# Where the outputs of the causal attention are divided by their sums

## The chip, the cores and the metric

The kernel runs on one NeuronCore of a Trainium2 chip. Its five engines (TensorE, VectorE, ScalarE, GpSimd, SyncE) have instruction streams of their own that meet only at semaphores. The metric is the device time of one execution in microseconds, the median of three runs.

## What is computed

A transformer block pair on x of shape (4, 2048, 256), 16 heads of 16: windowed attention, a linear layer, causal attention, the same linear layer, each on a layer norm of x and added to x. Cut to what matters here:

```python
x = x + _L0_attn_a_ref(_layernorm(x), w_qkv, w_proj, b_proj)   # keys within 32 of the query
x = x + _L0_ffn_ref(_layernorm(x), CB, SCB, bias)              # x @ CB.T * SCB / 127 + bias
x = x + _L0_attn_b_ref(_layernorm(x), Wq, Wk, Wv, Wo)          # causal, 16 heads
x = x + _L0_ffn_ref(_layernorm(x), CB, SCB, bias)

scores = jnp.where(causal_mask, m_inf, jnp.einsum('bhqd,bhkd->bhqk', q, k) * DIM_K ** (-0.5))
out = jnp.einsum('bhqk,bhkd->bhqd', jax.nn.softmax(scores), v)   # then merged and @ Wo
```

The softmax's division is the step in question: the kernel takes exp(score - maximum), multiplies by v, and divides by the sum of the exponentials later.

## The kernel before

The program is a row of stages with a barrier after each: setup, a first token stage (layer norm, q, k and v), the windowed attention, a middle token stage, the causal attention, a last token stage. What passes between stages lies in DRAM: the attention's outputs not yet divided (`attn["out"]`), the sums (`attn["sums"]`) and their inverses (`attn["inv"]`).

**Causal attention** (`attention_phase` with `windows` false). It has 16 steps (4 batches by 4 groups of 4 heads). A step has 40 units: a group `g` of 512 queries (there are 4) against a block of 128 keys, or a part of one. The work of a step is spread over slots by a planner: in slot `n`, TensorE does the jobs of unit `n % 40` of step `n // 40` (products of queries with keys for the row maxima, which VectorE reduces out of three PSUM banks), and the scores and values of the unit 20 slots back (`LEAD`). So the scores of a step run half a step behind its maxima. GpSimd splits the maxima of a group into three bf16 parts, TensorE turns them, ScalarE copies them out, and GpSimd places them as extra rows of the queries (`place`, L1082). ScalarE takes the exponentials. When the last unit of a query group is done, ScalarE copies `o_bank` to a quarter of `o_sb` (L984), where partitions 32j to 32j+15 hold the outputs of head j and partition 32j+16 the sums. `o_sb` has two halves of 1024 queries; a half is written again in the next step, after its stores are done (`out_done`).

SyncE issues in program order, and a wait holds all that is behind it. In the slot where a step's scores begin (slot 20 of the maxima) it loads Q for the step after next (L731, six transfers), and in the next slot K, once in four steps with the next batch's V ahead of it (L743). After a half of `o_sb` is copied it stores four heads' outputs (L859) and the sums (L861). Once in a step it reads the sums of the step before back as 128x64 (L852), VectorE inverts them at unit 20 (L1029), and SyncE stores them (L816) when it comes to it later.

**Last token stage** (`token_phase` with `w_qkv` None). It goes over 16 groups of 512 tokens. For each group SyncE loads the outputs (`load_at`, L316), the inverses, each repeated over the 16 rows of its head (`load_inv`, two transfers, L311) and x (`load_x`, L320), into rings of 4, 4 and 8. GpSimd multiplies outputs and inverses (`scale_a`, L463), TensorE projects (L579), VectorE adds to x (L417) and takes the statistics, ScalarE normalises, TensorE turns (L595) and applies the linear layer (L583), VectorE adds, SyncE stores (L356). The projection of group g stands in slot g+1, the linear layer of group g in slot g+4. The sums of the last step's heads come too late for the attention stage; they are read, inverted and stored at the start of this one (`last_sums`, L328, L405, L335), behind the eight x loads in SyncE's order.

## Time and profile before

| | us |
|---|---|
| median of three runs | 2787.55 (2781.47 to 2788.93) |
| the profiled execution | 2800.26 |
| its span, first to last instruction | 2798.5 |
| TensorE busy in the span | 2592.8 (93%) |
| VectorE busy | 2099.6 (75%) |
| ScalarE busy | 1747.2 (62%) |
| GpSimd busy | 720.4 (26%) |

The causal attention begins at 918 us and ends at about 2629 us of the span, some 1710 us; the last token stage takes the rest, some 170 us. In rows of the trace the engines are PE (TensorE), PEld (its weight loads), DVE (VectorE), ACT (ScalarE), POOL (GpSimd), SP (SyncE); L579 is line 579 of the kernel; SPq is a queue's issuing. A row of a timeline has its start and its length in us; `x6` merges six like instructions in a row; the bracket has the engine's idle time before it and what ended it. Times of one transfer "to landing" run from its issue to its last semaphore update.

### The profile page before, as it was taken

Reading aid. Unit: us, or ns where it says so; the run is one execution under the profiler, and the core shown is the slowest. Engines: PE = TensorE matmul, PEld = TensorE weight load, DVE = VectorE, ACT = ScalarE, POOL = GpSimd, SP = SyncE. Lnnn points to the kernel's source line nnn. Section 1 sums busy time; section 2 is a strip of 40 time slices with the busy share of each in tenths; the row PEclk is TensorE's granted clock in tenths of the full one; section 3 lists DMA queues with packets and bytes.
Section 4 is the critical chain, followed back from the end, with each engine's and each line's share of the span. In section 5 each row is a group of like instructions: output and inputs, shape, how many; then the busy total and the mean of one; then the engine's idle time right before and its main releaser. Section 6 shows DMA issues by size and latency. Waiting matters only on the chain. (4 is left out here: it accounts for less than half of the span.)

```text
span 2798.5 us, 61428 instructions
## 1 busy us (share of the span) xinstructions
PE 2592.8 (93%) x22724; PEld 1365.1 (49%) x22788; DVE 2099.6 (75%) x6645; ACT 1747.2 (62%) x2377; POOL 720.4 (26%) x1201
## 2 busy tenths in 40 slices
PE   6967889859998699999999999999999999999688
PEld 5855667648997233333333333333333333333278
DVE  5546889836664788888888888888888888888056
ACT  5944656536666166776766766766766766776433
POOL 3643555535554110110110110110110110110143
PEclk9987999989999599999999999999999999999899
DMA  7779887667745902101112102202102102000384
GB/s 235 261 232 213 249 233 201 172 175 228 227 155 181 237 5 55 47 9 55 57 31 55 51 5 55 77 11 55 51 5 55 51 5 55 6 5 11 95 253 140
DMA packets 207915, 300.85 MB, mean 108 GB/s; under 512 B 26844, under 2 KB 161280, under 8 KB 207584
## 3 DMA queue, kind: packets, MB, share of 16 engines
q1 hardware_dynamic: 205408, 292.92, 36.9%
q10 hardware_dynamic: 2208, 4.00, 0.6%
q8 instruction: 180, 2.95, 0.4%
q14 instruction: 119, 0.97, 0.1%
HBM read 192.76 MB, written 104.09 MB: 106 GB/s over the span
## 5 line engine op out<-in xcount | busy, mean ns | idle before, releaser
L1004 ACT ACTIVATE causal_probs<-causal_s_bank 128x1024 f32<-128x1024 f32 (+3 forms) x1280 | 1087.1, 894 | 457.9 <-PE causal_s_bank L895 311.0
L1059 DVE TENSOR_REDUCE causal_part<-causal_m_bank 128x1 f32<-128x512 f32 x1536 | 977.5, 684 | 128.5 <-PE causal_m_bank L948 121.6
L948 PE MATMUL causal_m_bank<-causal_KA,causal_QA 96*128 96x512 bf16 (+3 forms) x2560 | 776.7, 356 | 26.6 <-DMA causal_KA<-k_parts 18.9
L895 PE MATMUL causal_s_bank<-causal_QA,causal_KA 108*128 108x512 bf16 (+3 forms) x2560 | 705.9, 348 | 2.2 <-ACT causal_probs L1004 1.7
L925 PE MATMUL causal_o_bank<-causal_probs,causal_V 128*17 128x512 f32 (+3 forms) x5120 | 591.8, 534 | 0.4 <-ACT causal_probs L1004 0.4
L1055 DVE CUSTOM_DVE_ANT_0 causal_junk<-causal_m_bank,causal_mask_q 128x128 bf16<-128x128 f32 (+3 forms) x1024 | 446.4, 486 | 112.1 <-PE causal_m_bank L948 94.9
L948 PEld LDWEIGHTS causal_m_bank<-causal_KA,causal_QA 96*128 96x128 bf16 x2560 | 204.3, 97 | 646.4 <-DVE causal_part L1059 306.7
L1046 DVE CUSTOM_DVE_ANT_0 window_junk<-window_m_bank,window_mask_q 128x192 bf16<-128x192 f32 x1024 | 292.2, 353 | 77.9 <-PE window_m_bank L944 63.8
L895 PEld LDWEIGHTS causal_s_bank<-causal_QA,causal_KA 108*128 108x128 bf16 x2560 | 242.1, 98 | 193.4 <-ACT causal_probs L1004 24.2
L1109 POOL TENSOR_SCALAR causal_neg<-causal_top 128x16 f32<-128x16 f32 x64 | 17.1, 268 | 1233.4 <-DVE causal_top L1066 1233.4
L944 PE MATMUL window_m_bank<-window_KA,window_QA 96*128 96x192 bf16 x1024 | 160.2, 260 | 49.1 <-DMA window_KA<-k_parts 26.3
L899 PE MATMUL causal_s_bank<-causal_mask_k,ident_b 128*128 128x128 bf16 x1024 | 203.7, 220 | 0.0
L925 PEld LDWEIGHTS causal_o_bank<-causal_probs,causal_V 128*17 128x17 f32 x5120 | 84.8, 95 | 204.1 <-issue 185.9
L1004 ACT ACTIVATE window_probs<-window_s_bank 128x1024 f32<-128x1024 f32 x128 | 130.9, 1025 | 79.7 <-PE window_s_bank L890 79.6
L1082 POOL COPY causal_QA<-causal_low 12x2048 bf16<-12x2048 bf16 x64 | 120.9, 1889 | 225.9 <-ACT causal_low L993 225.9
L899 PEld LDWEIGHTS causal_s_bank<-causal_mask_k,ident_b 128*128 128x128 bf16 x1024 | 100.8, 98 | 49.7 <-issue 0.4
L1082 POOL COPY window_QA<-window_low 12x2048 bf16<-12x2048 bf16 x64 | 120.9, 1889 | 4.9 <-ACT window_low L993 0.9
L890 PEld LDWEIGHTS window_s_bank<-window_QA,window_KA 108*128 108x128 bf16 x2048 | 99.5, 100 | 39.3 <-issue 10.9
L890 PE MATMUL window_s_bank<-window_QA,window_KA 108*128 108x64 bf16 x2048 | 106.2, 196 | 8.1 <-issue 2.9
L944 PEld LDWEIGHTS window_m_bank<-window_KA,window_QA 96*128 96x128 bf16 x1024 | 68.3, 101 | 80.0 <-DVE window_part L1046 32.8
L488 POOL TENSOR_TENSOR middle_parts<-middle_R,middle_parts 128x512 bf16<-128x512 f32 x64 | 74.5, 1164 | 120.5 <-ACT middle_parts L531 116.3
L448 DVE TENSOR_TENSOR middle_R<-middle_qk_bank,middle_parts 128x512 f32<-128x512 f32 x64 | 44.1, 691 | 77.4 <-ACT middle_parts L527 77.4
(154 smaller groups left out, 3059.4 us busy)
## 6 DMA issues: line engine op xcount, KB each, us to landing
window_QA<-q_parts SPq DMA_DIRECT2D x90, 256.0 KB, 4.9
window_KA<-k_parts SPq DMA_DIRECT2D x90, 256.0 KB, 5.2
causal_QA<-q_parts SPq DMA_DIRECT2D x90, 256.0 KB, 4.4
causal_KA<-k_parts SPq DMA_DIRECT2D x90, 256.0 KB, 5.1
window_V<-values SPq DMA_DIRECT2D x32, 544.0 KB, 8.2
q_parts<-first_parts SPq DMA_DIRECT2D x32, 384.0 KB, 2.9
k_parts<-first_parts SPq DMA_DIRECT2D x32, 384.0 KB, 2.8
q_parts<-middle_parts SPq DMA_DIRECT2D x32, 384.0 KB, 2.8
```

Source lines behind the costliest of these rows:

```text
L488: pool.tensor_tensor(parts[:, n_qk % RING, 2, :], R[:, n_qk % RING, :], parts[:, n_qk % RING, 1, :], ALU.subtract).then_inc(low_done, 1)
L890: last = pe.matmul(bank[:, n * WQ:(n + 1) * WQ], KA[0:ROWS + TOPS, buf, j, q0:q0 + P], QA[0:ROWS + TOPS, buf, j, PAD + q0:PAD + q0 + WQ], ...
L895: last = pe.matmul(bank[:, off:GW], KA[0:ROWS + TOPS, buf, j, PAD + kb * P:PAD + (kb + 1) * P], QA[0:ROWS + TOPS, buf, j, PAD + g * GW + o ...
L899: last = pe.matmul(bank[:, off:off + P], w["ident_b"][:], mask_k[:], start=False, stop=True)
L925: last = pe.matmul(o_bank[32 * j:32 * j + VW, off:GW], V[:, buf, kb, k % NG * HG + j, :], probs[:, n_pv % 2, j, off:GW], start=first, stop ...
L944: last = pe.matmul(bank[:, x * KW:(x + 1) * KW], q_tile(t + x), KA[0:ROWS, buf, j, (t + x) * P:(t + x) * P + KW], start=True, stop=True)
L948: last = pe.matmul(bank[:, h * n:(h + 1) * n], q_tile(t, j + h), KA[0:ROWS, buf, j + h, PAD + c * GW:PAD + c * GW + n], start=True, stop=True)
L1004: act.activation(probs[:, n_pv % 2, 2 * half:2 * half + 2, off:GW], s_bank[:, n_half % 2, :, off:GW], ACT.Exp, scale=score_scale).then_inc ...
L1046: ins = dve.tensor_tensor_reduce(junk[:, n_job % 2, x * KW:(x + 1) * KW], bank[:, x * KW:(x + 1) * KW], mask_q[:, v, x * KW:(x + 1) * KW], ...
L1055: ins = dve.tensor_tensor_reduce(junk[:, n_job % 2, h * n:(h + 1) * n], bank[:, h * n:(h + 1) * n], mask_q[:, GW - n:GW], 1.0, LOWEST, ALU ...
L1059: ins = dve.tensor_reduce(part[:, j, t, c:c + 1], bank[:, 0:n], AX, ALU.max)
L1082: pool.tensor_copy(QA[TOP_ROWS, n // QG % BUFS, :, PAD + n % QG * GW:PAD + (n % QG + 1) * GW], low[TOP_ROWS, n % LOWS, :].unsqueeze(1).bro ...
```

## The change

In the causal stage, and only there, the outputs are divided before they are stored. When a half of `o_sb` is copied, SyncE stores its sums, waits, reads them back as 128x32, waits for VectorE's reciprocal, stores the inverses, waits, loads them four times 16 rows wide into a new tile `inv_all` (its other rows are set to one at the start), waits for GpSimd to multiply the half of `o_sb` by it, and only then stores the outputs. Each half step has a reciprocal of its own at fixed units of VectorE's stream: unit 37 for a step's first half, unit 26 of the next step for its second. GpSimd multiplies the first half after it has placed the fourth query group's maxima, the second after the third group's of the next step. The very last half (second half of the last step) is not multiplied.

The last token stage loads no inverses and GpSimd multiplies nothing, except in groups 14 and 15, the last half's tokens, for the four heads of the last step (64 partitions by 512). TensorE's projection waits for the outputs' load alone in the other groups. The sums of that last half are read as 128x32. The windowed attention and the middle token stage stay as they were.

```diff
@@ token_phase
+                def load_last_inv(g):
+                    src = attn["inv"][LAST_HEADS, g % QG * GW:(g % QG + 1) * GW]
+                    sp.dma_start(inv[(H // KC - HG) * D:P, g % A_RING, KC - 1, :],
+                                 src.unsqueeze(1).broadcast_to([HG, D, GW])).then_inc(inv_in[g % A_RING], 16)
...
                         load_at(g)
-                        load_inv(g)
+                        if not normed:
+                            load_inv(g)
...
+                if normed:
+                    sp.wait_ge(inv_out, 16)
+                    for g in range(first_scaled, NGR):
+                        load_last_inv(g)
...
-                    if w_proj is not None and 0 <= g < NGR - A_RING:
+                    if joined and not normed and 0 <= g < NGR - A_RING:
                         sp.wait_ge(scaled, g + 1)
...
-                    if stage == "scale_a":
+                    if stage == "scale_a" and normed and g >= first_scaled:
+                        own = at[(H // KC - HG) * D:P, g % A_RING, KC - 1, :]
+                        pool.wait_ge(at_in[g % A_RING], 16 * (g // A_RING + 1))
+                        pool.wait_ge(inv_in[g % A_RING], 16)
+                        pool.wait_ge(shift_done["f"], g - 1)
+                        pool.tensor_tensor(own, own, inv[(H // KC - HG) * D:P, g % A_RING, KC - 1, :],
+                                           ALU.mult).then_inc(scaled, 1)
+                    if stage == "scale_a" and not normed:
...
-                        if stage == "project":
-                            pe.wait_ge(scaled, g + 1)
+                        if stage == "project" and g < first_scaled:
+                            pe.wait_ge(at_in[g % A_RING], 16 * (g // A_RING + 1))
+                        elif stage == "project":
+                            pe.wait_ge(scaled, g - first_scaled + 1)
@@ attention_phase
-    INVERT_AT = (2, 0) if windows else (1, U // 2)
+    HALVES_AT = [LEAD + last_unit[1] + 6, LEAD + 6]
...
+                def normalise(k, half):
+
+                    h = 2 * k + half
+                    heads, cols = slice(k * HG, (k + 1) * HG), slice(half * 2 * GW, (half + 1) * 2 * GW)
+                    sp.dma_start(scr["sums"][heads, cols], o_sb[D:P:32, half, :]).then_inc(sums_out, 16)
+                    if h == 2 * STEPS - 1:
+                        return
+                    sp.wait_ge(sums_out, 16 * (h + 1))
+                    sp.dma_start(step_sums[:, 0], scr["sums"][heads, cols].rearrange("h (x c) -> h x c", c=SW)
+                                 ).then_inc(sums_in, 16)
+                    sp.wait_ge(inverted, h + 1)
+                    sp.dma_start(scr["inv"][heads, cols].rearrange("h (x c) -> h x c", c=SW), step_sums[:, 1]
+                                 ).then_inc(inv_out, 16)
+                    sp.wait_ge(inv_out, 16 * (h + 1))
+                    if not h:
+                        sp.wait_ge(inv_all_set, 1)
+                    for j in range(HG):
+                        sp.dma_start(inv_all[32 * j:32 * j + D, :], scr["inv"][k * HG + j:k * HG + j + 1, cols].broadcast_to([D, 2 * GW])
+                                     ).then_inc(inv_all_in, 16)
+                    sp.wait_ge(normed, h + 1)
...
                             sp.wait_ge(o_copied, k * QG + g + 1)
+                            if not windows:
+                                normalise(k, g // 2)
...
+                        if not windows and u == HALVES_AT[0]:
+                            invert(2 * k)
+                        if not windows and u == HALVES_AT[1] and k:
+                            invert(2 * k - 1)
...
+                if not windows:
+                    pool.memset(inv_all[:], 1.0).then_inc(inv_all_set, 1)
...
+                def multiply(n, k, half):
+
+                    h = 2 * k + half
+                    pool.wait_ge(low_in, n + 1)
+                    pool.wait_ge(inv_all_in, 16 * HG * (h + 1))
+                    pool.tensor_tensor(o_sb[:, half, :], o_sb[:, half, :], inv_all[:], ALU.mult).then_inc(normed, 1)
...
                         place(n)
+                        if g == 3:
+                            multiply(n, k, 0)
+                        elif g == 2 and k:
+                            multiply(n, k - 1, 1)
```

## Rows read from the trace of the kernel before

**Rows 1.** Table by stretches: length, then busy time (count) by engine, clock, DMA.
```profile
2000.00:2104.00 104.00, 103.66 (x721) 37.01 (x720) 88.95 (x230) 72.50 (x88) 11.99 (x24) 1.00 0.14 37
```
**Rows 2.** The chain that ended last: start, length, what.
```profile
2663.20 10.05 DMA last_inv<-attn_inv
...
2690.69 3.71 PE last_y_bank L579 x16
...
2699.03 3.71 PE last_y_bank L579 x16
```
**Rows 3.** Timeline of TensorE in the opening of the last stage.
```profile
2642.17 6.20 PE L579 MATMUL last_y_bank<-proj_b,last_at 128*128 128x256 f32 x16 [16.33 <-POOL last_at L463]
...
2670.89 0.87 PE L583 MATMUL last_y_bank<-ffn,last_xT_f 128*128 128x256 f32 x6
2679.97 6.07 PE L579 MATMUL last_y_bank<-proj_b,last_at 128*128 128x256 f32 x16 [8.21 <-POOL last_at L463]
```
**Rows 4.** Timeline of SyncE's queue in the opening of the last stage.
```profile
2631.16 0.39 SPq L316 DMA_DIRECT2D last_at<-attn_out  x1
...
2665.26 0.60 SPq L316 DMA_DIRECT2D last_at<-attn_out  x1
```
**Rows 5.** Landing: the last x loads; then outputs loaded alone, issued at 2744.5.
```profile
L320 SPq DMA_DIRECT2D last_X<-x x2: 1642/2544/3447, 2655.9 to 2657.6; - x2
DMA to landing us min/median/max: 10.7/10.7/10.7
...
DMA to landing us min/median/max: 4.5/4.5/4.5
```
**Rows 6.** View of the inverses' tile: issues and multiplies, ns min/median/max.
```profile
L311 SPq DMA_DIRECT2D last_inv<-attn_inv x32: 572/618/3396, 2631.6 to 2735.2; - x32
L463 POOL TENSOR_TENSOR last_at<-last_at,last_inv x16: 2339/2350/2360, 2639.8 to 2765.6; 128x1024 f32<-128x1024 f32 x16
```
**Rows 7.** Timeline of SyncE's queue: one step, and V in another step.
```profile
1391.31 3.12 SPq L743 DMA_DIRECT2D causal_V<-values  x4
...
2013.61 1.70 SPq L859 DMA_DIRECT2D attn_out<-causal_o_sb  x4
...
2015.94 4.24 SPq L731 DMA_DIRECT2D causal_KA<-k_parts  x6
...
2043.75 1.72 SPq L859 DMA_DIRECT2D attn_out<-causal_o_sb  x4
```
**Rows 8.** View of the keys' tile, in the step with V: issues and landing.
```profile
L731 SPq DMA_DIRECT2D causal_KA<-k_parts x6: 573/595/901, 1394.5 to 1398.0; - x6
DMA to landing us min/median/max: 6.5/7.0/9.8
```
**Rows 9.** Timeline of VectorE in the step of rows 1.
```profile
2011.31 0.54 DVE L1029 RECIPROCAL causal_step_sums<-causal_step_sums 128x64 f32<-128x64 f32 x1
...
2025.92 2.63 DVE L1059 TENSOR_REDUCE causal_part<-causal_m_bank 128x1 f32<-128x512 f32 x4 [0.51 <-PE causal_m_bank L948]
...
2052.81 7.54 DVE L1059 TENSOR_REDUCE causal_part<-causal_m_bank 128x1 f32<-128x512 f32 x12
```
**Rows 10.** Timelines of GpSimd and of TensorE, same step.
```profile
2068.58 1.89 POOL L1082 COPY causal_QA<-causal_low 12x2048 bf16<-12x2048 bf16 x1 [3.59 <-ACT causal_low L993]
2073.63 0.27 POOL L1109 TENSOR_SCALAR causal_neg<-causal_top 128x16 f32<-128x16 f32 x1 [3.17 <-DVE causal_top L1066]
...
2077.95 0.39 PE L964 MATMUL causal_m_bank<-ident_b,causal_top_parts 128*12 128x128 bf16 x4
```
**Rows 11.** Landing: keys (last column); sums read alone (2537.9); a store alone (2774.6).
```profile
causal_KA<-k_parts SPq DMA_DIRECT2D x90, 256.0 KB, 5.1
...
DMA to landing us min/median/max: 1.6/1.6/1.6
...
DMA to landing us min/median/max: 2.9/2.9/2.9
```
**Rows 12.** View of x's tile in the last stage: ns min/median/max.
```profile
L417 DVE TENSOR_TENSOR last_X<-last_y_bank,last_X x64: 678/690/693, 2646.1 to 2793.7; 128x512 f32<-128x512 f32 x64
```

More of the change, by code:

```diff
@@ L255, in token_phase @@
             at_in = [m.sem(f"at_in{i}") for i in range(A_RING)]
-            last_sums = m.sb("last_sums", [P, 2, HG * S // P])
+            SW = HG * (S // 2 if normed else S) // P
+            last_sums = m.sb("last_sums", [P, 2, SW])
             sums_in, inverted, inv_out, scaled = (m.sem(n) for n in ("sums_in", "inverted", "inv_out", "scaled"))
@@ L280, in token_phase @@
         LAST_HEADS = slice((STEPS - 1) * HG, STEPS * HG)
+        LAST_TOKENS = slice(S // 2 if normed else 0, S)
+        first_scaled = NGR - QG // 2 if normed else 0
         def last_heads(x):
-            return x[LAST_HEADS, :].rearrange("h (x c) -> (h x) c", c=HG * S // P)
+            return x[LAST_HEADS, LAST_TOKENS].rearrange("h (x c) -> h x c", c=SW)
         def slots(stages):
@@ L467, in _ @@
                         pool.wait_ge(mv_done[k], TG * (g + 1))
+                        if normed and g >= first_scaled - 1:
+                            pool.wait_ge(scaled, min(g + 2, NGR) - first_scaled)
                         if g:
@@ L680, in attention_phase @@
         V_BUFS = 1 if windows else 2
-        OUTS = HG + 1
+        OUTS = HG + 1 if windows else HG
         V = m.sb("V", [P, V_BUFS, VT, H, VW])
@@ L700, in attention_phase @@
         junk = m.sb("junk", [P, 2, GW], BF16)
-        step_sums = m.sb("step_sums", [P, 2, HG * S // P])
+        SW = HG * (S if windows else S // 2) // P
+        step_sums = m.sb("step_sums", [P, 2, SW])
+        if not windows:
+            inv_all = m.sb("inv_all", [P, 2 * GW])
         s_bank = m.ps("s_bank", [P, 2, 2, GW])
@@ L710, in attention_phase @@
         sums_in, inverted, inv_out = m.sem("sums_in"), m.sem("inverted"), m.sem("inv_out")
+        sums_out, inv_all_set, inv_all_in, normed = (m.sem(n) for n in ("sums_out", "inv_all_set", "inv_all_in", "normed"))
         qk_in = [m.sem(f"qk_in{k}") for k in range(BUFS)]
@@ L844, in _ @@
                     for k, g in copied_in(n):
-                        if k >= 2 and g == 1:
-                            store_inverse(k - 2)
-                        if k == STEPS - 1 and g == QG - 1:
-                            store_inverse(k - 1)
-                        if k and g == 1:
-                            sp.wait_ge(out_done[1], 16 * OUTS * k)
-                            sp.dma_start(step_sums[:, 0], step_heads(scr["sums"], k - 1)).then_inc(sums_in, 16)
+                        if windows:
+                            if k >= 2 and g == 1:
+                                store_inverse(k - 2)
+                            if k == STEPS - 1 and g == QG - 1:
+                                store_inverse(k - 1)
+                            if k and g == 1:
+                                sp.wait_ge(out_done[1], 16 * OUTS * k)
+                                sp.dma_start(step_sums[:, 0], step_heads(scr["sums"], k - 1)).then_inc(sums_in, 16)
                         if g % 2:
                             sp.wait_ge(o_copied, k * QG + g + 1)
+                            if not windows:
+                                normalise(k, g // 2)
                             cols = slice((g - 1) * GW, (g + 1) * GW)
@@ L860, in _ @@
                                     o_sb[32 * j:32 * j + D, half, :]).then_inc(out_done[half], 16)
-                            sp.dma_start(scr["sums"][k * HG:(k + 1) * HG, cols],
-                                         o_sb[D:P:32, half, :]).then_inc(out_done[half], 16)
+                            if windows:
+                                sp.dma_start(scr["sums"][k * HG:(k + 1) * HG, cols],
+                                             o_sb[D:P:32, half, :]).then_inc(out_done[half], 16)
                 for i in range(2):
                     sp.wait_ge(out_done[i], 16 * OUTS * STEPS)
-                sp.wait_ge(inv_out, 16 * (STEPS - 1))
+                sp.wait_ge(inv_out, 16 * (STEPS - 1 if windows else 2 * STEPS - 1))
+                if not windows:
+                    sp.wait_ge(sums_out, 16 * 2 * STEPS)
             @block.tensor
@@ L1032, in _ @@
                     for u in range(U):
-                        if u == INVERT_AT[1] and k >= INVERT_AT[0] + 1:
-                            invert(k - INVERT_AT[0] - 1)
+                        if windows and u == 0 and k >= 3:
+                            invert(k - 3)
+                        if not windows and u == HALVES_AT[0]:
+                            invert(2 * k)
+                        if not windows and u == HALVES_AT[1] and k:
+                            invert(2 * k - 1)
                         for i in jobs_at[u]:
@@ L1068, in _ @@
                                 n_top += 1
-                for k in range(STEPS - INVERT_AT[0] - 1, STEPS - 1):
+                for k in range(STEPS - 3, STEPS - 1) if windows else ():
                     invert(k)
@@ L1073, in _ @@
             def _(pool):
+                if not windows:
+                    pool.memset(inv_all[:], 1.0).then_inc(inv_all_set, 1)
                 for X in (QA, KA):
@@ L1095, in _ @@
                     k, g = n // QG, n % QG
+                    if not windows and (g == 0 and k or g == 3 and k):
+                        pool.wait_ge(normed, 2 * k - (g == 0))
                     if windows:
@@ L1157, in program @@
         attention_phase(nc, con, w, {"qk": qk, "v": v, **attn}, "causal", False, C ** -0.5)
-        token_phase(nc, dram, con, w, None, "last", rows(x2), rows(out), attn, "proj_b", None, True, None, False, False)
+        token_phase(nc, dram, con, w, None, "last", rows(x2), rows(out), attn, "proj_b", None, True, None, False, False, normed=True)
 _INS = {"x": "L0_attn_a_x", "w_qkv": "L0_attn_a_w_qkv", "w_proj": "L0_attn_a_w_proj", "b_proj": "L0_attn_a_b_proj",
```

4 lines of the change are left out of this document (2 added, 2 removed).

## The prediction

> **What bounds the kernel now.** I read four views. First the table by stretches: in one step of the causal stage TensorE is busy 103.66 of 104 us and VectorE 88.95, while GpSimd has 11.99 us of work and the DMA engines are 14% busy [rows 1]. So this stage is set by TensorE and VectorE running in lockstep (three PSUM banks between them); whatever GpSimd or SyncE does there is free until one of the two waits for it. Second the chain that ended last: in the last token stage it runs through SyncE's queue, then 10.05 us of the load of the inverses and GpSimd's multiply, and after the fifth projection it goes round TensorE and VectorE alone, one group every 8.34 us (2690.69 to 2699.03) [rows 2]. Third the timeline of TensorE: the second layer of group 0 ends at 2671.8, then TensorE stands idle for 8.21 us, until GpSimd's multiply lets the fifth projection start at 2679.97, and the first projection had to wait 16.33 us [rows 3]. So the last stage loses its time in the opening, waiting for inverses, and there alone: a multiply that GpSimd no longer does in the steady part is worth nothing, because no GpSimd instruction is on that cycle. Fourth SyncE's queue, which shows why: sixteen half-MiB transfers (four groups of outputs, four pairs of inverses, eight of x) are queued from 2631.16, and the fifth group's outputs are asked for only at 2665.26, behind all of them and the store of the last heads' inverse [rows 4].
>
> **The last token stage.** Four of those sixteen transfers go (the inverses), and with them the multiply ahead of each of groups 0 to 13. The fifth group's outputs still stand behind a wait on SyncE, now for the stored inverse, so I work out when they land.
> The two last x loads land at 2666.6 and 2668.3, 1.7 us apart [rows 5]. Lower bound for the last x after the change: a load of outputs with nothing ahead takes 4.5 us [rows 5], so the first lands at 2635.7, and eleven more at 1.7 us give 2654.4. Upper bound: today's mean pace, 37.1 us for sixteen, gives 27.8 us for twelve, 2659.0. I take 2656, nearer the lower one, because what is removed is the kind of load that stands in the chain for 10 us. The inverse's store is queued behind it: 0 to 2.9 us (a store alone takes 2.9 [rows 11]), I take 0.5. Then two loads of the four heads are issued, 2 x 0.62 = 1.2 us [rows 6], and the outputs need 4.5 us, plus 0 to 3 for the two small loads ahead, I take 1.5. Sum: 2656 + 0.5 + 1.2 + 6.0 = 2663.7, ends 2660.1 and 2670.6.
> The engines set a floor: four cycles of 8.34 us from the first outputs, of which three still have no linear layer (four quarters of 0.87 us, 3.5), and a first projection of 6.20 for 3.71 us [rows 2, 3]: 33.4 - 10.5 + 2.5 = 25.4, so 2661.1. The fifth projection thus moves from 2679.97 to 2663.7: **16.3 us gained**, ends 9.4 and 18.9. Eleven cycles and the tail after it stay as they are. The multiply for groups 14 and 15 is half as many elements on half the partitions, 1.2 us by halving 2.35 [rows 6], on a GpSimd that has lost fourteen of 2.35; its data are asked for three cycles ahead. Nothing for it.
>
> **The causal stage: GpSimd and VectorE.** GpSimd gains 31 multiplies of 128x1024, 2.35 us each [rows 6], 73 us. The one of the first half of a step follows the copy that ends at 2068.58 + 1.89 = 2070.5 and so ends at 2072.8; GpSimd's next work starts at 2073.63, and TensorE asks for its result only at 2077.95, 4.3 us later [rows 10], of which five instructions like the one at 2073.63 need some 1.4. So there is cover of 0.8 + 2.9 = 3.7 us, and a multiply that began more than that late would stop TensorE. The other half's falls in a gap of over 30 us. Taken at 0.
> VectorE gets 31 reciprocals of 32 columns for 15 of 64 at 0.54 us [rows 9]: 31 x 0.27 = 8.4 against 8.1 us. With twice as many waits I take 1 us, ends 0 and 8.4 (all exposed, those removed not). The memset of the new tile runs once, ahead of the pads, while the stage's first loads are under way: I take 0, ends 0 and the 2.35 us of a multiply as large.
>
> **The causal stage: SyncE's queue.** This is the risk. SyncE now waits in place for every link of a half step's chain, and the next K load (and twice the next batch's V), the stores of the outputs and the other half's sums are queued behind. Times from T, when the second half's outputs of the step before are copied (2013.61) [rows 7].
> VectorE's reciprocal for that half stands ahead of its 88th job, at T + 13.6 (two reductions of 0.66 into the row of 2025.92), that of the first half ahead of the 128th, at T + 41.7 (four of 0.63 into the row of 2052.81) [rows 9]. The first is safe: store and read back, even with 5.1 us for a read behind loads and 2.9 for the store [rows 11], is T + 8. From it: reciprocal over T + 13.9, store 2.9 (16.9), four broadcast loads issued over 1.3 and landing 2.0 after the last (20.2; a small read alone takes 1.6 [rows 11]), multiply (22.6), four stores of outputs 1.7 [rows 7] (24.4). Then the K load: six issues over 4.24 us [rows 7], the last landing 5.1 after its issue [rows 11], T + 33.1. The other half's outputs are copied at T + 30.1 (2043.75); its sums queue behind K, 0.5 more, and come back 1.8 later: T + 35.5, **6.2 us before VectorE wants them**. No stall in an ordinary step.
> In two steps V comes in front of K (a third such load, in step 0, has no half step before it). From V's issue at 1391.31 to K's last landing at 1398.0 + 9.8 it is 16.5 us [rows 7, 8]: T + 40.9, sums back at T + 43.2, a stall of 1.5 us on VectorE, and with it TensorE, twice: **3 us lost**, ends 0 and 14 (transfers 5.5 us slower in all). K and V are not needed for more than a step, and the buffer that the late stores empty is written again only in the next step's same half: no cost.
>
> **The sum.** -16.3 + 1 + 3 = -12.3 us. Against the profiled run's own 2800.26 this is 2788; that run is 12.7 above the median of 2787.55, and from the median I forecast **2775.2**.
>
> **Rivals.** (1) *Not faster, but slower*: the chain from reciprocal to reciprocal takes more than the 6.2 us of cover. From there each us costs eleven ordinary steps (the last two load no K) and two V steps, 13 us. The mechanism would be the broadcast loads: the trace has only one such kind, and it stands in the chain for 10.05 us. With 8 us more, ordinary steps stall 1.8 and V steps 9.5: 20 + 19, net +24, **2811**. Against it: that load was behind megabytes of x, and these are 64 KB in an idle queue. Chance 0.14.
> (2) No stall in the V steps and the engines' floor: -18.9 + 1, **2770**. Chance 0.14.
> (3) The removal does only half of what it says, because the fifth group's load keeps its place behind the stored inverse: 2670.6, a gain of 9.4, less 1 and 5: **2784**. Chance 0.20.
> (4) GpSimd's multiply holds up VectorE while it runs: 73 us at VectorE's share of 88.95 in 104 is 62, **2837**. Against it: VectorE's 64 additions beside sixteen such multiplies all took 678 to 693 ns [rows 12]. Chance 0.02.
>
> Beside (4): the Trainium skill (SBUF — State Buffer, "SBUF: two separate sides") has VectorE and GpSimd share a port pair as an exclusive lock, for VectorE instructions with two SBUF inputs or in a two-port mode; the additions of that row have one input in PSUM, so the trace agrees without testing it, and by that rule the causal reductions from PSUM would be untouched as well.
> Beside (3): the Trainium skill (DMA: Bandwidth & Descriptors, "Why a DMA increments its semaphore by 16 and not by 1") lets a DMA run on the largest number of engines up to 16 that divides the slowest dimension on both sides; by that the four-head loads and the new sums reads would have four engines, which no row here shows directly.
>
> **How the numbers follow.** A measurement of this kernel tells about 0.3%, 8.4 us, from no change. The forecast (0.50) is beyond that in nine cases of ten; with (2), faster is 0.59. The rest of it and (3) are the same, 0.25; (1) and (4) are slower, 0.16. The range takes in (2) and (3) and the forecast with a few us of stall: 2764 to 2795, leaving out (1) and (4).
>
> **What would show it.** The fifth projection near 2664 on the old scale, less than 5 us idle before it, and cycles of 8.34 us after it: the gain. An ordinary causal step still 104 us long, with no idle time of VectorE before its reciprocals but in the two V steps: the cover. Multiplies of 2.35 us ending before GpSimd's next maxima. I am wrong if ordinary steps grow, if VectorE waits for the sums in them, or if the opening of the last stage still waits for DMA until 2670.

## The result, and the profile after

The changed kernel takes **2765.64 us** (median of 11 runs, 2762.81 to 2777.13) beside 2786.30 (11 runs, 2776.08 to 2798.03) of the kernel before on the same chips: ratio **0.9938, interval 0.9922 to 0.9954**, that is 17.3 us less (12.8 to 21.7; the two medians alone lie 20.7 us apart, the two means 17.0), more than the 0.3% that a measurement tells. Forecast were 2775.2 and a gain of 12.3, range 2764 to 2795. The execution that the profile shows took 2770.68 us, its span is 2768.9.

The spans of the two profiled executions differ by 29.6 us, but 12.4 of them lie ahead of the causal stage (its first key product stands at 929.27 before and at 916.90 after), in stages that the change leaves alone and whose length varies from run to run (in the nine experiments that key product stands between 906.2 and 922.6). So all comparisons below are made from a mark inside the stage. Worked out from the start times of instructions in each kernel's timeline (us):

| | before | after | difference |
|---|---|---|---|
| one causal step | 104.11 | 104.19 | +0.08 |
| causal stage, first key product to last value product | 1695.97 | 1697.04 | +1.07 |
| from there to the first load of the last stage | 5.92 | 6.51 | +0.59 |
| last stage: first load to fifth projection | 48.81 | 30.03 | -18.78 |
| last stage: first load to last matmul | 162.26 | 143.35 | -18.91 |
| sum | 1864.15 | 1846.90 | **-17.25** |

The sum agrees with the measured -17.3.

**The causal stage.** Table by stretches, the same step as [rows 1], then the opening of the last stage (length, busy time of PE, PEld, DVE, ACT, POOL with counts, clock, DMA share, GB/s):
```profile
2000.00:2104.00 104.00, 103.66 (x719) 36.80 (x719) 88.71 (x231) 72.15 (x89) 16.73 (x26) 1.00 0.16 41
2640.00:2660.00 20.00, 15.05 (x92) 13.54 (x91) 10.58 (x28) 6.64 (x14) 3.96 (x10) 0.83 0.57 178
```
GpSimd has 4.7 us more work in a step, two multiplies, and TensorE is as full as it was. The views of VectorE's two lines and of GpSimd's multiply (count, ns min/median/max, first and last start):
```profile
L1084 DVE RECIPROCAL causal_step_sums<-causal_step_sums x31: 342/343/346, 1001.6 to 2564.6; 128x32 f32<-128x32 f32 x31
...
L1152 POOL TENSOR_TENSOR causal_o_sb<-causal_o_sb,causal_inv_all x31: 2357/2364/2374, 1016.8 to 2578.4; 128x1024 f32<-128x1024 f32 x31
...
L1118 DVE TENSOR_REDUCE causal_part<-causal_m_bank x1536: 628/681/694, 924.6 to 2569.0; 128x1 f32<-128x512 f32 x192
```
SyncE's queue, first in a step with V (the T of the prediction is 1376.57 there), then in an ordinary step (T = 2001.72): L850 stores sums, L854 reads them back, L857 stores the inverses, L863 broadcasts them, L911 stores outputs, L771 and L759 load V and K:
```profile
1376.57 0.55 SPq L850 DMA_DIRECT2D attn_sums<-causal_o_sb  x1
...
1390.47 0.53 SPq L857 DMA_DIRECT2D attn_inv<-causal_step_sums  x1
1392.42 1.70 SPq L863 DMA_DIRECT2D causal_inv_all<-attn_inv  x4
1398.62 1.70 SPq L911 DMA_DIRECT2D attn_out<-causal_o_sb  x4
1400.43 2.60 SPq L771 DMA_DIRECT2D causal_V<-values  x4
1403.08 3.78 SPq L759 DMA_DIRECT2D causal_KA<-k_parts  x6
1407.22 0.55 SPq L850 DMA_DIRECT2D attn_sums<-causal_o_sb  x1
1414.16 0.55 SPq L854 DMA_DIRECT2D causal_step_sums<-attn_sums  x1
...
2001.72 0.55 SPq L850 DMA_DIRECT2D attn_sums<-causal_o_sb  x1
2005.24 0.57 SPq L854 DMA_DIRECT2D causal_step_sums<-attn_sums  x1
2015.62 0.53 SPq L857 DMA_DIRECT2D attn_inv<-causal_step_sums  x1
2017.57 1.70 SPq L863 DMA_DIRECT2D causal_inv_all<-attn_inv  x4
...
2025.50 3.76 SPq L759 DMA_DIRECT2D causal_KA<-k_parts  x6
2031.87 0.55 SPq L850 DMA_DIRECT2D attn_sums<-causal_o_sb  x1
2033.75 0.57 SPq L854 DMA_DIRECT2D causal_step_sums<-attn_sums  x1
```
VectorE, the reciprocal in the step with V that waits for the read back of 1414.16:
```profile
1418.36 0.34 DVE L1084 RECIPROCAL causal_step_sums<-causal_step_sums 128x32 f32<-128x32 f32 x1
```
No bracket stands behind it: VectorE did not wait. The sums of that step were back at 1416.24, 2.1 us before it; in the ordinary step they were back at 2035.83 and wanted at 2043.52, 7.7 us before. This margin, the cover of the chain, is 4.9 to 7.8 us for the first halves of ordinary steps, 2.1 and 1.9 us in the two steps with V, and over 7 us for the second halves. Nowhere in the 31 is there a wait for the sums.

GpSimd at the first half's multiply, which answers to [rows 10]:
```profile
2056.93 1.89 POOL L1143 COPY causal_QA<-causal_low 12x2048 bf16<-12x2048 bf16 x1 [3.69 <-ACT causal_low L1048]
2058.90 2.36 POOL L1152 TENSOR_TENSOR causal_o_sb<-causal_o_sb,causal_inv_all 128x1024 f32<-128x1024 f32 x1
2062.05 0.27 POOL L1179 TENSOR_SCALAR causal_neg<-causal_top 128x16 f32<-128x16 f32 x1 [0.79 <-DVE causal_top L1125]
```
It ends 0.79 us before the next maxima come, 0.8 as forecast.

**The last stage.** SyncE's queue and, below it, TensorE in the opening, the lines that answer to [rows 4] and [rows 3]:
```profile
2620.46 0.38 SPq L319 DMA_DIRECT2D last_at<-attn_out  x1
...
2625.53 9.37 SPq L323 DMA_DIRECT2D last_X<-x  x5
2634.95 1.38 SPq L345 DMA_DIRECT2D attn_inv<-last_last_sums  x1
2642.56 1.13 SPq L328 DMA_DIRECT2D last_inv<-attn_inv  x2
2643.73 2.54 SPq L319 DMA_DIRECT2D last_at<-attn_out  x4
```
```profile
2637.75 3.62 PE L604 MATMUL last_y_bank<-proj_b,last_at 128*128 128x256 f32 x16
...
2650.49 5.90 PE L604 MATMUL last_y_bank<-proj_b,last_at 128*128 128x256 f32 x16 [4.95 <-DMA last_at<-attn_out]
...
2661.04 3.69 PE L604 MATMUL last_y_bank<-proj_b,last_at 128*128 128x256 f32 x16 [0.49 <-DVE last_X L431]
...
2669.39 3.69 PE L604 MATMUL last_y_bank<-proj_b,last_at 128*128 128x256 f32 x16 [0.49 <-DVE last_X L431]
```
In the kernel before, four more loads of inverses (half a MiB for each of groups 4 and 5) stood directly ahead of the load of the fifth group's outputs:
```profile
2662.49 2.72 SPq L311 DMA_DIRECT2D last_inv<-attn_inv  x4
```
They are gone too. The sixteen half-MiB transfers of the opening have become twelve, but the wait for the stored inverse is still there: SyncE stands from 2636.33 to 2642.56, asks for the fifth group's outputs at 2643.73, and they land 6.7 us later. The fifth projection starts after 4.95 us of idle time and takes 5.90 us where the others take 3.69: the granted clock of these 20 us is 0.83, that is, part of them ran at 1.2 instead of 2.4 GHz. From the sixth projection on the cycle is 8.34 us, as in [rows 2].

So the 18.8 us up to the fifth projection are made of four parts. The last x lands 15.2 us earlier (21.8 us after the first load, not 37.0). The outputs land 6.7 us after their issue and not 12.3, which is 5.5 less. GpSimd's multiply, 2.5 us with its hand-over, is gone from this path. Against that the outputs are now asked for 1.5 us after the last x has landed, where they were asked for 2.9 us before it: 4.4 us back.

### The profile page after: what moved, and what is told of

Read it like the earlier page. It is cut to its first block and busy times, and to the rows that moved or that the text cites. A ratio compares the mean times of both kernels' runs of the same rounds, so it can differ in the third digit from the quotient of the medians.

```text
span 2768.9 us, 61717 instructions
## 1 busy us (share of the span) xinstructions
PE 2590.4 (94%) x22788; PEld 1357.8 (49%) x22788; DVE 2096.5 (76%) x6661; ACT 1747.1 (63%) x2377; POOL 760.1 (27%) x1219
## 5 line engine op out<-in xcount | busy, mean ns | idle before, releaser
L1003 PE MATMUL causal_m_bank<-causal_KA,causal_QA 96*128 96x512 bf16 (+3 forms) x2560 | 778.0, 356 | 26.4 <-DMA causal_KA<-k_parts 18.8
L950 PEld LDWEIGHTS causal_s_bank<-causal_QA,causal_KA 108*128 108x128 bf16 x2560 | 242.1, 98 | 192.4 <-ACT causal_probs L1059 24.2
```

Of the source, the lines that this page charges most:

```text
L950: last = pe.matmul(bank[:, off:GW], KA[0:ROWS + TOPS, buf, j, PAD + kb * P:PAD + (kb + 1) * P], QA[0:ROWS + TOPS, buf, j, PAD + g * GW + o ...
L1003: last = pe.matmul(bank[:, h * n:(h + 1) * n], q_tile(t, j + h), KA[0:ROWS, buf, j + h, PAD + c * GW:PAD + c * GW + n], start=True, stop=True)
```

## The experiments

The theory: the gain is the earlier fifth projection of the last stage, because the inverses of six groups, half a MiB each (four in the opening, two more directly ahead), are gone from SyncE's queue ahead of its load; the causal stage pays next to nothing because its chain of small transfers fits into the cover. The rivals ask whether the multiply and not the loads made the gain, whether the causal stage hides a loss (or a gain), how wide the cover is, and what the wait that stayed costs. In all of them the time is measured beside the kernel before on the same chip, and the lengths are taken as in the table above.

**e1: the loads back, the multiply not.** Groups load as many inverses as before, into a tile that nobody reads:
```diff
+                def load_unused(g):
...
                         load_at(g)
-                        if not normed:
+                        if normed:
+                            load_unused(g)
+                        else:
                             load_inv(g)
```


> The changed kernel, with the sixteen pairs of inverse loads issued again in their old places into a tile that nobody reads; no multiply comes back. The fifth projection came 48.8 us after the last stage's first load before the change and 30.0 us after it since. If the queue is what the inverse loads cost, it comes after 48 to 53 us (the loads again in front, and the wait for the stored inverse now ahead of the fifth group's load as well), and the 8.34 us cycles stay. If the multiply or the waits on GpSimd were the cost, it stays at 30 to 33 us.

Measured: 2793.76 (one run; before 2786.14). SyncE's queue and TensorE:
```profile
2620.78 0.38 SPq L330 DMA_DIRECT2D last_at<-attn_out  x1
...
2659.17 1.10 SPq L339 DMA_DIRECT2D last_inv<-attn_inv  x2
...
2663.02 1.07 SPq L330 DMA_DIRECT2D last_at<-attn_out  x1
```
```profile
2674.24 5.25 PE L623 MATMUL last_y_bank<-proj_b,last_at 128*128 128x256 f32 x16 [16.40 <-DMA last_at<-attn_out]
```
The fifth projection is 53.46 us after the first load, just above the 48 to 53 expected and later than before (48.81), since the wait for the stored inverse now stands ahead of its load as well; TensorE is idle for 16.40 us ahead of it. The loads, with no multiply, take the whole gain away.

**e2: the multiply back, the loads not.** Groups 0 to 13 are multiplied by a tile of ones, with the shape and the waits of before:
```diff
+                    if stage == "scale_a" and normed and g < first_scaled:
+                        pool.wait_ge(at_in[g % A_RING], 16 * (g // A_RING + 1))
+                        pool.tensor_tensor(at[:, g % A_RING], at[:, g % A_RING], ones_all[:], ALU.mult).then_inc(scaled, 1)
...
-                        if stage == "project" and g < first_scaled:
-                            pe.wait_ge(at_in[g % A_RING], 16 * (g // A_RING + 1))
-                        elif stage == "project":
-                            pe.wait_ge(scaled, g - first_scaled + 1)
+                        if stage == "project":
+                            pe.wait_ge(scaled, g + 1)
```


> The changed kernel, with GpSimd multiplying the outputs of groups 0 to 13 again, by a tile of ones that needs no load. If the multiply only stands between load and projection, the fifth projection comes 32.4 us after the stage's first load (30.0 + 2.35) and the cycles after it stay at 8.34 us: 2 to 3 us in all. If relieving GpSimd was worth something in the steady part, the cycles become longer than 8.34.

Measured: 2761.40 (one run; before 2786.14). TensorE, with the first load at 2610.55:
```profile
2630.36 3.72 PE L611 MATMUL last_y_bank<-proj_b,last_at 128*128 128x256 f32 x16 [3.40 <-POOL last_at L489]
...
2643.11 3.69 PE L611 MATMUL last_y_bank<-proj_b,last_at 128*128 128x256 f32 x16 [0.53 <-DVE last_X L434]
2651.45 3.69 PE L611 MATMUL last_y_bank<-proj_b,last_at 128*128 128x256 f32 x16 [0.49 <-DVE last_X L434]
```
The fifth projection is at 32.56, close to the number expected, but not simply for the reason expected: GpSimd's multiply for it ends at 2642.65, and yet what ended the wait was VectorE, one cycle after a fourth projection that came late too (24.25 after the first load, 17.30 in the changed kernel). The multiplies move all of the first five projections; the fifth then follows without idle time and at full clock, and the next cycle is 8.35 instead of 10.55. From first load to last matmul it is 143.65 us beside 143.35. So beside a kernel whose fifth projection waits for its transfer, fourteen multiplies cost 0.3 us, less than profiled runs of one and the same last stage differ (142.12 in e7, 143.35 in the changed kernel): their removal by itself adds nothing that shows. In an opening without that wait they might well cost something: in e2 the third projection waits 3.40 us for GpSimd, and the fourth starts 6.8 us later than in e6 below. No run has the multiplies in the opening of e6.

**e3: the causal stage alone.** The last stage of before, after the causal stage of the change (the outputs of that attention, but those of the very last half, are divided twice):
```diff
-def token_phase(..., pos, windows, normed=False):
+def token_phase(..., pos, windows):
...
-                        if not normed:
-                            load_inv(g)
+                        load_inv(g)
```


> The causal stage of the change with the last token stage of before (the outputs are divided twice: their values are not the reference's). Theory: a causal step of 104.19 us against 104.11, 1 us in all, no wait of VectorE for sums; the fifth projection again 48.8 us after the stage's first load. So 0 to 2 us slower than before. Rival: GpSimd's 73 us of multiplies and 8 MB of broadcast loads cost more than the step lengths show, 5 us or more.

Measured: 2790.62 (10 runs) beside 2786.14 (18): ratio 1.0018, interval 1.0001 to 1.0034, that is +5 us (0.3 to 9.5). By the lengths: a step 104.20, the causal stage 1698.28 (+2.3), 0.6 to the first load, the last stage 161.77 (-0.5). By time alone the theory (0 to 2 us) and the rival (5 or more) cannot be told apart. The lengths add up to +2.4, and they repeat: the six runs with this causal stage (the changed kernel, e1, e2, e3, e5, e6) have 1697.0 to 1698.3 us for it, the two with the old one (before, e4) 1696.0 and 1695.9. The change in the causal stage costs something, by the lengths 1 to 2.4 us.

**e4: the last stage alone.** The causal stage of before, the last stage of the change (the division is left out, but for the last heads in groups 14 and 15):
```diff
-    HALVES_AT = [LEAD + last_unit[1] + 6, LEAD + 6]
+    INVERT_AT = (2, 0) if windows else (1, U // 2)
...
-                            if not windows:
-                                normalise(k, g // 2)
```


> The causal stage of before with the last token stage of the change (the division is left out, but for the last heads in groups 14 and 15). Theory: the whole gain, 18 us, the fifth projection 30 us after the stage's first load, the step 104.11 us. Rival: part of the measured gain of 17 us belongs to the causal stage or to chance, and this kernel gains 10 us or less.

Measured: 2772.47 (9 runs) beside 2786.14 (18): ratio 0.9950, interval 0.9934 to 0.9967, that is -13.9 us (-9.2 to -18.4). The interval just holds the 18 us of the theory and the 10 of the rival. By the lengths the last stage is 139.06, -23.2, more than this interval holds, in a profiled run that was the fastest of the nine (2762.77); the causal stage is as before (1695.87). Its fifth projection, with the first load at 2616.87:
```profile
2644.81 3.72 PE L604 MATMUL last_y_bank<-proj_b,last_at 128*128 128x256 f32 x16 [1.67 <-DMA last_at<-attn_out]
```
The same code starts it 27.93 us after the first load where the changed kernel takes 30.03: the last x lands at 20.6 instead of 21.8, the outputs 5.8 us after their issue instead of 6.7. With 1.67 us of idle time instead of 4.95 it runs at 3.72 instead of 5.90, and the stage is 4.3 shorter, for 2.1 of start. In e7, e8 and e9, which have this last stage behind the new causal stage, the fifth projection comes 29.3, 29.6 and 29.9 us after the first load and the stage takes 142.1 to 142.4. So these four runs differ by 0.7 us at that point and e4 lies 1.4 us ahead of the nearest: something that the causal stage leaves behind may have a part in it. What it is stays open.

Timed apart, the two halves of the change give +5 and -13.9, together 8.4 us less than the 17.3 that both gain at once. Each of the three intervals is some 4.5 us wide on either side, which nearly covers that. How the gain splits is not settled by time; the lengths put all of it in the last stage.

**e5: the two loads of four heads behind the fifth group's outputs.** The wait for the stored inverse stays where it is:
```diff
-                    for g in range(first_scaled, NGR):
-                        load_last_inv(g)
...
+                    if normed and t == A_RING + 1:
+                        for g in range(first_scaled, NGR):
+                            load_last_inv(g)
```


> The changed kernel, with the loads of the outputs of groups 4 to 7 issued ahead of the two four-head loads of inverses, still behind the wait for the stored inverse. The outputs' load took 6.7 us to land behind those two; alone such a load takes 4.5. Theory: the fifth projection comes 2 us earlier, 27.9 us after the stage's first load. Rival: the two small loads do not hold it up, and it stays at 30.0.

Measured: 2769.12 (one run; before 2786.63). With the first load at 2623.71, the outputs are asked for at 2645.36 (21.65 after it; 23.27 in the changed kernel) and land 4.1 us later instead of 6.7:
```profile
2645.36 1.90 SPq L319 DMA_DIRECT2D last_at<-attn_out  x4
```
```profile
2651.18 3.69 PE L605 MATMUL last_y_bank<-proj_b,last_at 128*128 128x256 f32 x16 [0.53 <-DVE last_X L432]
```
The projection is 27.47 after the first load, 2.56 earlier. Its outputs are there at 25.8, so it is VectorE that it waits for now: the fourth projection starts at 19.15 in this run (17.30 in the changed kernel), and the fifth follows it by a cycle of 8.32. The stage is 138.57, 4.8 shorter: what the start does not explain is the clock, 3.69 instead of 5.90 for the projection.

**e6: neither in the way.** The wait for the stored inverse goes behind, too:
```diff
-                if normed:
-                    sp.wait_ge(inv_out, 16)
-                    for g in range(first_scaled, NGR):
-                        load_last_inv(g)
...
+                    if normed and t == A_RING + 2:
+                        sp.wait_ge(inv_out, 16)
+                        for g in range(first_scaled, NGR):
+                            load_last_inv(g)
```


> The changed kernel, with the wait for the stored inverse and the two four-head loads moved behind the loads and the first store of the opening. Theory: the fifth group's outputs are asked for right behind the last x, land before TensorE is done with the second layer of group 0, and the fifth projection starts without a wait, 25.5 us after the stage's first load, at 3.7 instead of 5.9 us: 6 to 7 us faster than the change, 23 to 25 us faster than before. Rival: another load or VectorE takes the place of the wait, and it gains 2 us or less over the change.

Measured: 2768.16 (6 runs) beside 2786.63 (11): ratio 0.9934, interval 0.9909 to 0.9960. SyncE's queue and TensorE:
```profile
2616.79 0.38 SPq L319 DMA_DIRECT2D last_at<-attn_out  x1
...
2631.99 1.35 SPq L345 DMA_DIRECT2D attn_inv<-last_last_sums  x1
2633.39 4.85 SPq L319 DMA_DIRECT2D last_at<-attn_out  x4
```
```profile
2642.54 3.69 PE L604 MATMUL last_y_bank<-proj_b,last_at 128*128 128x256 f32 x16 [0.54 <-DVE last_X L431]
```
The outputs are asked for 6.7 us earlier in the stage, and the fifth projection, at 25.76, waits for no transfer. The kernel takes 18.4 us less than before (11.1 to 25.4), where 23 to 25 were forecast. The last stage is 136.86, 25.4 shorter than before, 6.5 shorter than in the changed kernel and 5.3 to 5.6 shorter than in e7, e8 and e9. Both kernels beat the one before; that this one beats the changed kernel shows in the stage's length, while the two ratios (0.9934 and 0.9938) cannot tell 6.5 us apart.

**e7: the first half's reciprocal two units earlier.** A unit of the stream is 104.19 / 40 = 2.6 us, so this takes 5.2 us of cover from that half's chain:
```diff
-    HALVES_AT = [LEAD + last_unit[1] + 6, LEAD + 6]
+    HALVES_AT = [LEAD + last_unit[1] + 4, LEAD + 6]
```


> The changed kernel, with the first half's reciprocal two units of VectorE's stream earlier (about 5.1 us). In the two steps with V the sums came back 2.1 us before they were wanted, in the others 7.7 us. If a late sum stops VectorE and TensorE one for one, the two V steps grow by 3 us each, to 107.2 us, the others stay at 104.19: 6 us in all. If the lockstep takes it up, no step grows.

Measured: 2778.04 (one run; before 2786.63). Thirteen steps of fifteen are 104.11 long (one 104.27); the two with V are 108.69 and 110.09. VectorE in the first of these, and the table of that stretch:
```profile
1415.23 0.35 DVE L1084 RECIPROCAL causal_step_sums<-causal_step_sums 128x32 f32<-128x32 f32 x1 [3.05 <-DMA causal_step_sums<-attn_sums]
```
```profile
1412.00:1425.00 13.00, 10.24 (x65) 3.15 (x63) 8.58 (x20) 4.54 (x8) 0.00 (x0) 0.87 0.11 25
```
In the ordinary steps no reciprocal waits. The V steps had 2.1 and 1.9 us of cover: the missing 3.1 and 3.3 are the 3.05 and 3.38 us for which VectorE is idle. But the price was taken as one for one, and it is more: the first V step is 4.6 us longer than its neighbours and the second 6.0, that is 10.6 us for 6.4 us of waiting, where 6 were forecast. TensorE stood idle for 2.63 of the 3.05, the granted clock of the 13 us is 0.87, and a key product right after the wait takes 0.63 instead of 0.38 us.

And there is a by-product: the other steps are 104.11 long again, with the same 31 reciprocals. So the 0.08 us by which a step grew in the changed kernel come from the place of the first half's reciprocal, and not from the length of the reciprocals.

**e8: four units earlier.**
```diff
-    HALVES_AT = [LEAD + last_unit[1] + 6, LEAD + 6]
+    HALVES_AT = [LEAD + last_unit[1] + 2, LEAD + 6]
```


> The same with four units (about 10.2 us). One for one: ordinary steps grow by 2.5 us to 106.7, the two V steps by 8 us to 112, some 50 us in all. If the lockstep takes up a part: clearly less than 106.7 in the ordinary steps.

Measured: 2866.97 (one run; before 2786.63). Steps are 108.2 to 110.8 long, the two with V 114.1 and 114.2. The table by stretches before and after a reciprocal that waited 4.64 us:
```profile
2085.00:2101.00 16.00, 16.00 (x119) 5.79 (x118) 12.66 (x33) 11.12 (x15) 2.35 (x1) 1.00 0.51 132
2101.00:2110.00 9.00, 4.93 (x17) 1.17 (x17) 4.07 (x7) 2.05 (x2) 0.00 (x0) 0.62 0.16 35
```
VectorE waits for sums sixteen times, 70.0 us in all; the causal stage is 93.2 us longer than the changed kernel's, and the clock falls from 1.00 to 0.62 at the wait. This is the slow case of rival (1): the 10.4 us taken are more than the 4.9 to 7.8 us that an ordinary step has, so every step stalls. One for one 106.7 us were forecast for an ordinary step, 112 for one with V and some 50 us in all. It is nearly twice that, because the cover was taken as 7.7 us in all ordinary steps and because 70.0 us of waiting cost 93.2, 1.3 for one.

**e9: the first half multiplied three times.** Two further passes on GpSimd, so that its work ends some 4.7 us later:
```diff
+                    if half == 0:
+                        for i in range(2):
+                            pool.tensor_tensor(o_sb[:, half, :], o_sb[:, half, :], inv_all[:], ALU.mult).then_inc(again, 1)
+                            pool.wait_ge(again, 2 * k + i + 1)
```


> The changed kernel, with the first half of each step multiplied three times instead of once (so its values are not the reference's): GpSimd ends 4.7 us later. Before it, 0.8 us lay between its multiply and its next work, and TensorE asks for that work's result 4.25 us after it starts, of which it needs 1.4: cover of 3.7 us in all. Theory: each step grows by what exceeds the cover, 1.0 to 1.2 us, 15 to 18 us in all. Rival: GpSimd's multiplies hold up VectorE while they run, and a step grows by about 4 us, 60 us in all. Second rival: more cover behind TensorE's request, no step grows.

Measured: 2798.02 (one run; before, there, 2797.26). GpSimd, then TensorE at the wait for its result, then VectorE at like places of two steps:
```profile
2079.54 4.79 POOL L1155 TENSOR_TENSOR causal_o_sb<-causal_o_sb,causal_inv_all 128x1024 f32<-128x1024 f32 x2
2084.41 2.37 POOL L1157 TENSOR_TENSOR causal_o_sb<-causal_o_sb,causal_inv_all 128x1024 f32<-128x1024 f32 x1
2086.87 0.26 POOL L1184 TENSOR_SCALAR causal_neg<-causal_top 128x16 f32<-128x16 f32 x1
```
```profile
2088.41 0.38 PE L1020 MATMUL causal_m_bank<-ident_b,causal_top_parts 128*12 128x128 bf16 x4 [1.39 <-POOL causal_top_parts L1192]
```
```profile
2104.30 0.22 DVE L1126 TENSOR_REDUCE causal_top<-causal_part 128x16 f32<-128x64 f32 x1
...
2209.96 0.22 DVE L1126 TENSOR_REDUCE causal_top<-causal_part 128x16 f32<-128x64 f32 x1
```
A step is 105.66 long, 1.47 more where 1.0 to 1.2 were forecast, and TensorE's wait of 1.39 carries it. The two passes end 4.9 us later than the one would (7.24 for three, 2.36 for one), and 3.5 of that found cover: the 3.7 us that the prediction read from [rows 10] were right to 0.2. Were VectorE held while GpSimd multiplies, as in rival (4), the step would have grown by some 4 us; it did not.

## Why the prediction was right, point by point

**The opening of the last stage**: right in mechanism, 2.5 us too small. Against the stage's first load the forecast was 32.5 us for the fifth projection (2663.7 - 2631.16), and it came at 30.0. By its own pieces: the last x was taken at 24.8 after the first load and landed at 21.8 (bounds were 23.2 and 27.8, so even the lower bound was too late: four loads less made 37.1 - 21.8 = 15.3 us, 3.8 each, where the mean of the sixteen was 2.3); the store of the inverse 0.5, measured 0.3; the two issues 1.2 and 1.2; the outputs 6.0, measured 6.7. e1 and e2 show that it was the loads: with them back the gain is gone, with the multiply back it stays. The forecast read the queue of before as sixteen transfers and a store ahead of the fifth group's outputs and left out the inverses of groups 4 and 5; that cost it nothing, because it added up the time after the change from the transfers that are left. The multiplies of groups 14 and 15 take 1.27 us (1.2 forecast), and no cycle grows for them.

**The floor of the engines** was put 29.9 us after the first load; e6 has 25.8, because the three cycles without a linear layer took 5.02, 3.62 and 4.40 us there, and not 7.3, 4.8 and 4.8. In the changed kernel it would be 17.30 + 8.32 = 25.6. The wait hid this: the fifth projection of the changed kernel lies where the floor was put, but for another reason. Rival (2), which named 2770 (-17.9), is nearest to what was measured, and half of its reason is wrong: there was no stall in V steps, but the opening was not at the engines' floor.

**The wait that stayed.** Rival (3) had the fifth group's load behind the stored inverse and landing 39.4 us after the first load. It does keep that place, but lands at 30.0, since the last x lands at 21.8 and not at 27.8 and the store 0.3 us after it and not 2.9. What e6 gives back, 6.5 us, is mostly not that wait: in e5 the wait stayed, and the outputs were there at 25.8, about when the engines could take them. The price is the two loads of four heads, which the prediction took at 1.2 for the issue and 0 to 3 behind it: 128 KB each, they make the 512 KB behind them land 6.7 us after the issue (6.2 to 6.6 in e7, e8 and e9) instead of 4.1 (e5), and what that delays is then made longer by the clock. In the trace the semaphore of a four-head load shows five updates, the first 1.0 us after its issue and the other four 3.1 to 6.2 us after it; that of an eight-head load of the kernel before shows nine, that of the outputs' load sixteen. The Trainium skill (DMA: Bandwidth & Descriptors, "Why a DMA increments its semaphore by 16 and not by 1") lets the slowest dimension set how many engines carry a transfer, four of them for four heads, and has the issuing sequencer write what is missing to sixteen at once. The trace agrees: one early update, and then one for each of four engines.

**The causal stage.** Ordinary steps: 6.2 us of cover were forecast, 7.7 are there in the step shown and 4.9 to 7.8 in all of them. The last K was forecast at T + 33.1 and landed at 2034.83, T + 33.1; the sums were forecast back at T + 35.5 and were back at T + 34.1, because their store landed ahead of the last K and not behind it. V steps: the term that was mis-sized. A stall of 1.5 us each was forecast, and 2.1 and 1.9 us of cover are there. Two pieces: the chain up to V is 0.5 us shorter (V issued at T + 23.9 instead of 24.4), since the store of the inverses takes 1.9 us and not the 2.9 of [rows 11], the links behind it take 0.6 more, and the forecast's own pieces add up to T + 24.2; and V and K together take 14.2 us, not 16.5. The remaining 0.6 us lie in the sums behind them. Three us of loss became none. The reciprocals: 31 at 0.34, not the 0.27 of halving, and still the stage is only 1.07 us longer, 0.08 in each step; forecast 1. The size was right by luck: the 1 us was taken for waits around the reciprocals, there are none, and e7 shows that it hangs on the place of one of them.

**What was not in the sum**: 0.6 us at the end of the causal stage, where the sums are now stored ahead of the last outputs and not behind them.

**The sum.** Forecast -16.3 + 1 + 3 = -12.3; measured -18.9 + 1.1 + 0.6 = -17.2. Of the 4.9 between them 2.6 are the opening and 3 the V steps, less 0.7 for the end of the stage and the steps. The forecast of "faster" held, and the range held the time, 1.6 us above its lower end.

**Rival (1)**, the chain later than its cover, was no idle fear: the V steps have 2.1 us left, and e7 and e8 show what happens when they are gone, at a price of 1.5 and 1.8 for one in e7. What spoke against it decided: the broadcast loads, 10.05 us in [rows 2], land 2.4 us after their issue (median of 124; 2.0 to 3.5). **Rival (4)**: the maxima that VectorE reduces out of PSUM take 628/681/694 ns beside 31 multiplies of GpSimd and took 626/681/693 without them:
```profile
L1059 DVE TENSOR_REDUCE causal_part<-causal_m_bank x1536: 626/681/693, 937.1 to 2580.3; 128x1 f32<-128x512 f32 x192
```
The Trainium skill (SBUF — State Buffer, "SBUF: two separate sides") has the two engines lock one port pair against each other for VectorE's instructions with two SBUF inputs or in a two-port mode; these reductions read PSUM alone, and the rows agree.

## What to carry to other kernels

Look for the stage that is waiting and ask what stands in its queue: work taken from an engine while something else is waited for (fourteen multiplies, 0.3 us) was worth next to nothing, and the inverses taken from ahead of one load were worth 18.9 us. When loads are removed, look at what is left in front of the next one, and put small loads that are wanted late behind the large one that is wanted first: by the stage's length, though not yet by the timed runs, another 5 to 6.5 us were to be had so. A chain of small dependent transfers can be laid into a busy stage if its last link's time is set against the time at which it is wanted, in the worst step and not in the mean one; here 2 us decided between nothing and several us a step.

## What the runs showed that was not expected

- A wait of TensorE can cost more than its length. After 4.95 us of idle time the fifth projection took 5.90 us instead of 3.69 (after 1.67 us, in e4, 3.72; after 2.79, 2.94 and 3.83 us, in e7, e8 and e9, 5.41, 5.41 and 5.12), and after 2.63 us in e7 a key product took 0.63 instead of 0.38, at a granted clock of 0.87 over 13 us. So the stage lost 6.5 us for a start 4.3 us late, and a step 4.6 us for a wait of 3.05.
- The same code landed its loads 0.9 to 1.2 us apart in two runs (e4 and the changed kernel), which with the clock made 4.3 us of difference in the stage; three more runs with the new causal stage lie near the changed kernel, so this may be more than chance.
- The last stage was 23.2 us shorter in e4's profiled run, while its timing gives 13.9 (9.2 to 18.4); that run was the fastest of nine. One profiled run is one draw: the lengths show where time goes, and the timed runs how much it is.
